# A graph network on one core: the gathers of six passes read their indices from the resident tile, and GpSimd's program for them is written out

## The chip, the core and the metric

The kernel runs on one core of a Trainium2 chip. A core has TensorE (PE in the profile; PEld is its weight load), VectorE (DVE), ScalarE (ACT), GpSimd (POOL) and SyncE (SP, which here only issues DMAs). All DMAs, whoever issues them, are moved by the core's 16 DMA engines. The metric is device time in microseconds (us) for the whole program, lower is better.

## What is computed

Four graph networks in a row over 100,000 nodes with 64 features and 50,000 edges that are sorted by destination, each followed by a sum with its input and a layer norm:

```
x = layernorm(x + gcn(x))          # two graph convolutions, relu(h[src]*norm summed by dst)
x = layernorm(x + appnp(x))        # 10 steps of h = 0.9 * sum_by_dst(h[src]) + 0.1 * h0
x = layernorm(x + mpnn(x))         # 3 layers: relu([x_dst, x_src, attr] @ Wm + b), summed by dst, update
x = layernorm(x + attention(x))    # softmax by dst over relu([x_src, x_dst] @ W.T + b)
```

Here `layernorm(v) = (v - mean) / sqrt(var + eps)` without scale or shift, and "sum by dst" is `segment_sum`. Only nodes that have an edge need the full graph work; the kernel therefore holds the state by edge.

## The kernel before, in words

The edges are padded to 51,200 and cut into NS = 50 blocks of 1,024. A block is two halves of 512 edges (`h`), and two blocks (`u` = 0, 1) make one iteration, so a pass over the edges is 25 iterations. The features lie on the partitions and edges on the free axis: rows 0 to 63 of a tile belong to the destination side, rows 64 to 127 to the source side. Sums by destination are scans (TENSOR_TENSOR_SCAN on DVE) along the edges.

The function `node_pass` is one such pass. It is called eight times: `first`, `gcn1`, `gcn2`, `appnp_end`, `update` twice, `attend`, `finish`. The six in the middle have a node table `tab` in HBM as input and gather from it; `appnp_pass`, which fills the middle of the program with nine passes of its own, has gathers of its own and is not touched. In an iteration of a gathering pass:

- GpSimd issues 16 indirect DMAs (8 for `u` = 0, then 8 for `u` = 1; QJ = 4), each of which gathers 128 rows of 64 floats into `G` by one column of indices. The index columns come from the small tile `I` (two buffers, one for each `u`), which is loaded from the resident index tile `idx_all` (`idx_src_gl` or `idx_src_gf`, whole in SBUF since the prologue). Before the 8 gathers of a `u` GpSimd waits for that index load (`idx`) and until the last content of this half of `G` was used (`flipped`).
- ScalarE issues these index loads: the first two ahead of its loop, the others at the head of iteration t for t+1, each after the gathers of its `u` in iteration t have landed (`got`). The last iteration stands outside the loop, without loads.
- TensorE transposes ("flips") `G` into `psT`, first the 8 blocks of `u` = 0, then the 8 of `u` = 1 (L1254); ScalarE copies the lower halves to `AG` (L1324). TensorE, ScalarE and VectorE then go through the layer (for `gcn1`: `Y` from `AG`, a matmul, relu, scaling, scan `ST`, transposes back L1291, copy `SR` L1367).
- In `spread_totals` VectorE spreads the sums of the pass before (`TOT`, loaded from `totT`) over the edges by a masked scan (L1399, L1406) for the iteration t+1.
- SyncE's queue is one list: in its loop it issues the loads of t and then the stores of t-1. A load waits until its buffer is free, a store until its data is made, and everything behind it in the list waits as well. The mask load `KW` of `maskw` waits for the scans of the iteration before.

Every wait goes through `hold`, which first waits for `begun` and then for the semaphores it is given; a count that depends on the loop's variable is first computed into a register. The stages `stage(...)` that surround a pass prepare and clear its semaphores on GpSimd. The index of a block is

```
def order(direction, t, u):
    return 2 * t + u if direction == "F" else (NS - 1 - u) - 2 * t
```

Of the kernel before, what the change touches and what calls it, by code (L numbers as in the profile page):

```python
# [27 lines left out]
P = 128  # L28
SUP = 1024
HALF = 512  # L30
QJ = HALF // P
NS = -(-N_EDGES // (2 * SUP)) * 2
# [12 lines left out]
def build(nc, x, src, dst, edge_attr, W1, b1, W2, b2, msg_w, msg_b, upd_w, upd_b,  # L45
          W_lin, b_lin, W_out, b_out, out):
    f32, f16, bf16, i32 = (mybir.dt.float32, mybir.dt.float16, mybir.dt.bfloat16, mybir.dt.int32)
# [56 lines left out]
    def hold(eng, *waits):  # L104

        values = []
        for i, (_, v) in enumerate(waits):
            if not isinstance(v, int):  # L110
                reg = wait_regs.get((eng.engine, i))
                if reg is None:
                    reg = wait_regs[eng.engine, i] = eng.alloc_register(f"wait_value{i}")
                eng.reg_mov(reg, v)  # L114
                v = reg
            values.append(v)
        eng.wait_ge(begun, 1)
        for (s, _), v in zip(waits, values):
            eng.wait_ge(s, v)  # L119
# [44 lines left out]
    def freed2(t, u, h):  # L164
        return 4 * t + 2 * u + h - 3 + CREDIT

    with ctx:
# [566 lines left out]
        def order(direction, t, u):  # L734

            return 2 * t + u if direction == "F" else (NS - 1 - u) - 2 * t
# [305 lines left out]
        def node_pass(kind, direction, tab_in=None, tab_out=None, tot_in=None, tot_out=None,  # L1042
# [27 lines left out]
            counts += ["cent", "sq", "var", "ln", "rs", "x"] if norm else []  # L1070
            counts += ["back", "read"] if kind != "attend" else []
            dmas = ["maskw", "state"]
            dmas += ["idx", "got"] if gather else []
            dmas += ["maskl", "tot"] if kind != "first" else []
            dmas += ["row"] if scaled else []
            dmas += ["nsrc"] if kind == "gcn2" else []
# [7 lines left out]
            with stage(counts, dmas, stores) as (block, S, sbt, pst):  # L1084
# [5 lines left out]

                TOT, AG = (two("TOT"), two("AG")) if kind != "first" else (None, None)
                if gather:
                    I = sbt("I", [P, 2, 2 * QJ], i32)
                    G = sbt("G", [P, 2, 2 * QJ, P])
                if skip:
                    XS = two("XS")
# [110 lines left out]
                def _(pool):  # L1207
                    if message:
                        nc.gpsimd.memset(AT[:], 0.0).then_inc(S["at_zero"], 1)
                    if gather:  # L1210

                        nc.gpsimd.memset(G[:], 0.0).then_inc(S["flipped"], 1)
                        pool.wait_ge(S["flipped"], 1 + CREDIT)
                        with pool.Fori(0, NS // 2) as t:
                            for u in range(2):
                                hold(pool, (S["idx"][u], t * 16 + 16), (S["flipped"], freed2(t, u, 1) + 1))
                                for q in range(2 * QJ):
                                    nc.gpsimd.indirect_dma_start(  # L1218
                                        out=G[:, u, q, D:P], out_offset=None, in_=tab[tab_in][:, :],
                                        in_offset=bass.IndirectOffsetOnAxis(ap=I[:, u, q:q + 1], axis=0),  # L1220
                                    ).then_inc(S["got"][u], 16)
                    if kind == "finish":
                        top = pool.to_reg(N_NODES - 1)
# [74 lines left out]
                def _(act):  # L1298

                    act.preload_act_table_set("natural_log_exp_and_others")  # L1300

                    def idx_load(t, u):
                        act.dma_start(I[:, u, :], idx_all[:, bass.DynSlice(order(direction, t, u) * (2 * QJ), 2 * QJ)]
                                      ).then_inc(S["idx"][u], 16)

                    def iteration(t, more):
                        def ac(name, o, i, func, b, needs, frees=(), store=None, scale=1.0, us=units):

                            for u, h in us:
# [2 lines left out]
                                nc.scalar.activation(o(u, h), i(u, h), func, bias=bias[:, b:b + 1], scale=scale  # L1312
                                                     ).then_inc(S[name], 1)

                        if more:
                            for u in range(2):

                                hold(act, (S["got"][u], t * (32 * QJ) + 32 * QJ))
                                idx_load(t + 1, u)
                        if gather:  # L1320
                            for u, h in units:

# [45 lines left out]
                                               psM[u][h][:, 0:QJ * D].rearrange("p (j d) -> p j d", d=D)).then_inc(S["read"], 1)  # L1368


                    if gather:
                        for u in range(2):
                            idx_load(0, u)
                    with act.Fori(0, NS // 2 - 1) as t:
                        iteration(t, gather)
                    iteration(NS // 2 - 1, False)

                @block.vector
                def _(dve):
# [177 lines left out]
```

## Time and profile before

| | |
|---|---|
| median of 3 runs | 11878.62 us (11875.64 to 11884.09) |
| the profiled execution: its own time | 11875.14 us |
| its span, first to last instruction | 11873.1 us |
| PE / DVE / ACT / POOL busy | 60% / 54% / 33% / 67% of the span |
| gathers of the six passes (L1218) | 2400, busy 2758.8 us |
| gathers of the APPNP passes (L832) | 3600, busy 3449.4 us |

The profile is one execution, taken by the hardware profiler. An engine's busy time leaves out waits, register work and the issuing of DMAs; for POOL a gather counts as busy while it makes its descriptors. A group of instructions is given by source line, engine, operation and tiles; behind the bar stand its busy time, the mean of one in ns, and the idle time of the engine ahead of them with what ended it. "issue" as a releaser means that the engine waited for nothing the profile shows. A wait for several semaphores is put down to the one that the profile takes for the last, so that "PE psT" at a gather can stand for the index load as well. The stretches of the six passes, by their gathers, begin at 1691 (`gcn1`), 2395 (`gcn2`), 7991 (`appnp_end`), 8723 and 9436 (`update`) and 10141 us (`attend`).

### The profile page before, as it was taken

To read this page: it belongs to the slowest core of one execution; us is meant where nothing else is said; L and a number is where in the kernel's file an instruction comes from. 1 tells how busy PE (TensorE), PEld (TensorE's weight loads), DVE (VectorE), ACT (ScalarE), POOL (GpSimd) and SP (SyncE) were. 2 spreads that over 40 slices of the span, in tenths; PEclk is the share of its full clock that TensorE was granted. 3 is DMA by queue.
4 is the path that set the end of the run, shared out by engine and by line. 5 is a ranking of instruction groups with operands and counts; after the bars stand their busy time and mean duration, and the time that the engine had idled before them with its cause. 6 is when DMAs were issued, how large, how long until landed. Compare 5 with 4: busy or idle time off the path is not lost. (4 is left out here: it accounts for less than half of the span.)

```text
span 11873.1 us, 166754 instructions
## 1 busy us (share of the span) xinstructions
PE 7168.0 (60%) x25619; PEld 4363.9 (37%) x25619; DVE 6405.3 (54%) x9958; ACT 3934.3 (33%) x7639; POOL 7968.1 (67%) x7620
## 2 busy tenths in 40 slices
PE   6711124466676767667676767527777777676444
PEld 3311112234454545444454545323334344332222
DVE  7811138878644444444444444437754444556887
ACT  1100012245433333333333333205433333454555
POOL 5767777756576767667676767666656566564555
PEclk9855555667676767677676767658778788888666
DMA  3233347777522222222222222337756666565222
GB/s 62 58 72 59 65 99 213 207 211 221 168 77 70 77 70 77 71 71 76 71 77 71 76 71 76 89 94 207 210 167 178 163 180 178 185 203 161 97 96 81
DMA packets 1097201, 1412.26 MB, mean 119 GB/s; under 512 B 473869, under 2 KB 721019, under 8 KB 1096760
## 3 DMA queue, kind: packets, MB, share of 16 engines
q1 hardware_dynamic: 678680, 1029.03, 28.8%
q0 software_dynamic: 243264, 233.94, 10.6%
q10 hardware_dynamic: 175200, 148.74, 4.0%
q14 instruction: 46, 0.38, 0.0%
q8 instruction: 11, 0.18, 0.0%
HBM read 879.18 MB, written 536.54 MB: 119 GB/s over the span
## 5 line engine op out<-in xcount | busy, mean ns | idle before, releaser
L832 POOL DMA_INDIRECT G<-tab,I x3600 | 3449.4, 958 | 1363.0 <-issue 1070.1
L1218 POOL DMA_INDIRECT G<-tab,I x2400 | 2758.8, 1149 | 1440.7 <-issue 754.8
L865 DVE TENSOR_TENSOR_SCAN ST<-K,ST,psT 64x512 f32<-64x512 bf16 x900 | 1144.1, 1271 | 565.9 <-PE psT L914 513.3
L914 PE MATMUL psT<-ident,M 128*64 128x128 f32 x3600 | 761.0, 368 | 846.9 <-issue 760.9
L914 PEld LDWEIGHTS psT<-ident,M 128*64 128x64 f32 x3600 | 506.7, 148 | 1076.0 <-issue 987.7
L1254 PE MATMUL psT<-ident,G 128*128 128x128 f32 x2400 | 501.3, 384 | 609.8 <-issue 416.8
L1228 POOL DMA_INDIRECT out_y<-SR,IO x400 | 545.5, 1364 | 411.1 <-issue 364.8
L847 DVE TENSOR_TENSOR M<-G,a_src 128x256 f32<-128x256 f32 x900 | 358.3, 424 | 824.6 <-DMA G<-tab,I 809.2
L1399 DVE SCALAR_TENSOR_TENSOR TOT<-KW,TOT 64x512 f32<-64x512 bf16 x500 | 324.9, 668 | 681.4 <-DMA TOT<-totT 679.8
L921 PE MATMUL psB<-ident,ST 64*128 64x64 f32 x3600 | 637.3, 310 | 56.6 <-issue 56.6
L1254 PEld LDWEIGHTS psT<-ident,G 128*128 128x128 f32 x2400 | 418.8, 202 | 675.5 <-issue 675.5
L1406 DVE TENSOR_TENSOR_SCAN AG<-KW,AG,TOT 64x512 f32<-64x512 bf16 x500 | 635.4, 1271 | 46.2 <-DVE AG L1406 24.4
L921 PEld LDWEIGHTS psB<-ident,ST 64*128 64x128 f32 x3600 | 499.0, 210 | 431.2 <-issue 431.2
L1436 DVE TENSOR_TENSOR_SCAN ST<-KW,ST,MG 64x512 f32<-64x512 bf16 (+1 forms) x400 | 513.4, 1284 | 147.9 <-ACT MG L1312 71.9
L1324 ACT COPY AG<-psT 64x512 f32<-64x512 f32 x600 | 308.0, 585 | 842.3 <-issue 419.1
L1001 ACT COPY SR<-psB 128x256 f32<-128x256 f32 x900 | 311.8, 371 | 801.5 <-PE psB L921 779.5
L668 PE MATMUL psF<-ident,GX 128*128 128x128 f32 x400 | 97.0, 424 | 775.1 <-DVE GX L706 415.8
L378 POOL DMA_INDIRECT G<-in_x,I x400 | 437.3, 1093 | 143.4 <-issue 131.8
L1312 ACT ACTIVATE MG<-psT,bias 128x512 f32<-128x512 f32 x500 | 340.4, 686 | 563.8 <-PE psT L1245 536.5
L1291 PE MATMUL psM<-ident,ST 64*128 64x64 f32 x2000 | 321.7, 304 | 299.3 <-DVE ST L1436 299.0
L881 DVE SCALAR_TENSOR_TENSOR Yr<-psC,Sr 128x250 f32<-128x250 f32 x200 | 83.7, 419 | 737.0 <-ACT Sr L995 737.0
L596 POOL DMA_INDIRECT T<-node_table,I x400 | 380.1, 950 | 124.5 <-issue 121.6
(233 smaller groups left out, 15697.0 us busy)
## 6 DMA issues: line engine op xcount, KB each, us to landing
tab<-SR ACTq DMA_DIRECT2D x450, 256.0 KB
X<-state_X SPq DMA_DIRECT2D x200, 512.0 KB, 6.3
G<-tab,I POOLq DMA_INDIRECT x6000
tab<-SR SPq DMA_DIRECT2D x300, 256.0 KB
TOT<-totT SPq DMA_DIRECT2D x300, 256.0 KB, 4.4
state_X<-XO SPq DMA_DIRECT2D x150, 512.0 KB
totT<-ST SPq DMA_DIRECT2D x250, 256.0 KB
K<-maskF SPq DMA_DIRECT2D x450, 128.0 KB, 2.9
```

Of the source, the lines that this page charges most:

```text
L378: nc.gpsimd.indirect_dma_start(out=G[:, u, q, 0:D], out_offset=None, in_=x[:, :], in_offset=bass.IndirectOffsetOnAxis(ap=I[:, u, q:q + 1], ...
L596: nc.gpsimd.indirect_dma_start(out=T[:, u, q, :], out_offset=None, in_=node_table[:, :], in_offset=bass.IndirectOffsetOnAxis(ap=I[:, u, 0, ...
L832: nc.gpsimd.indirect_dma_start(out=G[:, u, q, :], out_offset=None, in_=tin[:, :], in_offset=bass.IndirectOffsetOnAxis(ap=I[:, u, q:q + 1], ...
L847: nc.vector.tensor_tensor(M[:, q, :], G[:, u, q, :], a_src[:, bass.DynSlice(q0 + h * QJ, QJ)].unsqueeze(2).to_broadcast([P, QJ, D]), ALU.m ...
L865: nc.vector.tensor_tensor_scan(out=ST[:, u, h * HALF:(h + 1) * HALF], data0=K[:, u, h * HALF:(h + 1) * HALF], data1=psT[h][0:D, :], initia ...
L914: last = nc.tensor.transpose(psT[h][0:D, :].rearrange("f (p j) -> f j p", j=QJ)[:, j, :], M[:, h * QJ + j, :], ident[:])
L921: last = nc.tensor.transpose(psB[h][:, j * D:(j + 1) * D], ST[:, u, h * HALF:(h + 1) * HALF].rearrange("f (p j) -> f j p", j=QJ)[:, j, :], ...
L1218: nc.gpsimd.indirect_dma_start(out=G[:, u, q, D:P], out_offset=None, in_=tab[tab_in][:, :], in_offset=bass.IndirectOffsetOnAxis(ap=I[:, u, ...
L1228: nc.gpsimd.indirect_dma_start(out=out[:, :], out_offset=bass.IndirectOffsetOnAxis(ap=IO[:, u, q:q + 1], axis=0), in_=SR[:, u, q, :], in_o ...
L1254: last = nc.tensor.transpose(psT[u][h][:].rearrange("f (p j) -> f j p", j=QJ)[:, j, :], G[:, u, h * QJ + j, :], ident[:])
L1406: nc.vector.tensor_tensor_scan(out=along(AG[low, u, cols(h)]), data0=along(KL[low, u, cols(h)]), data1=along(TOT[low, u, cols(h)]), initia ...
L1436: nc.vector.tensor_tensor_scan(out=along(out_[part, u, cols(h)]), data0=along(mask[part, u, cols(h)]), data1=along(data(u, h)), initial=ca ...
```

## The change

In the six gathering passes the tile `I`, its loads, the semaphore `idx` and ScalarE's waits for `got` ahead of the loads are gone. The gathers take their index column straight from `idx_all`. Since that column must then be known when the program is built, GpSimd's loop over the iterations is written out: 25 times 16 gathers stand one after the other. ScalarE's last iteration no longer differs from the others and goes back into the loop.

```
-            dmas += ["idx", "got"] if gather else []
+            dmas += ["got"] if gather else []
...
-                        with pool.Fori(0, NS // 2) as t:
+                        for t in range(NS // 2):
                             for u in range(2):
-                                hold(pool, (S["idx"][u], t * 16 + 16), (S["flipped"], freed2(t, u, 1) + 1))
+                                c = order(direction, t, u) * (2 * QJ)
+                                hold(pool, (S["flipped"], freed2(t, u, 1) + 1))
                                 for q in range(2 * QJ):
                                     nc.gpsimd.indirect_dma_start(
                                         out=G[:, u, q, D:P], out_offset=None, in_=tab[tab_in][:, :],
-                                        in_offset=bass.IndirectOffsetOnAxis(ap=I[:, u, q:q + 1], axis=0),
+                                        in_offset=bass.IndirectOffsetOnAxis(ap=idx_all[:, c + q:c + q + 1], axis=0),
                                     ).then_inc(S["got"][u], 16)
...
-                    def iteration(t, more):
+                    def iteration(t):
...
-                        if more:
-                            for u in range(2):
-
-                                hold(act, (S["got"][u], t * (32 * QJ) + 32 * QJ))
-                                idx_load(t + 1, u)
...
-                    if gather:
-                        for u in range(2):
-                            idx_load(0, u)
-                    with act.Fori(0, NS // 2 - 1) as t:
-                        iteration(t, gather)
-                    iteration(NS // 2 - 1, False)
+                    with act.Fori(0, NS // 2) as t:
+                        iteration(t)
```

POOL's program at the start of `gcn2`, before: one iteration of the loop is all that stands there (ISA and REGISTER_ALU rows compute the counts to wait for).

```order
L1212 MEMSET G 128x2048
L1214 UNCONDITIONAL_BRANCH [waits flipped_3]
L1214 ISA
L1218 DMA G<-tab,I 128x64 [waits flipped_3,idx0_3,begun]
L1218 DMA G<-tab,I 128x64 x7
L114 ISA
L1218 DMA G<-tab,I 128x64 [waits flipped_3,idx1_3,begun]
L1218 DMA G<-tab,I 128x64 x7
L1214 REGISTER_ALU
L1214 COMPARE_AND_BRANCH
```

The same place now: each pair of rows is one block, and there are 50 such pairs in a pass.

```order
L1211 MEMSET G 128x2048
L1218 DMA G<-tab,idx_src_gf 128x64 [waits flipped_3,begun]
L1218 DMA G<-tab,idx_src_gf 128x64 x7
L1218 DMA G<-tab,idx_src_gf 128x64 [waits flipped_3,begun]
L1218 DMA G<-tab,idx_src_gf 128x64 x7
L1218 DMA G<-tab,idx_src_gf 128x64 [waits flipped_3,begun]
```

The waits for `idx0` and `idx1`, the register work and the branch are gone from POOL, and nothing has come between the gathers.

ACT's program at the head of an iteration of `gcn2`, before: the two loads for the next iteration, each behind its wait for landed gathers, and then the copies to `AG`.

```order
L1374 ISA
L1303 ISA [waits got0,begun]
L1303 DMA I<-idx_src_gf 128x8
L1303 ISA [waits got1,begun]
L1303 DMA I<-idx_src_gf 128x8
L114 ISA
L1324 COPY AG<-psT_3 64x512 [waits u1_3,flipped_3,begun]
L114 ISA
L1324 COPY AG<-psT_3 64x512 [waits u1_3,flipped_3,begun]
```

And now:

```order
L1362 ISA
L1315 COPY AG<-psT_3 64x512 [waits u1_3,flipped_3,begun]
L114 ISA
L1315 COPY AG<-psT_3 64x512 [waits u1_3,flipped_3,begun]
```

The first copy to `AG` is the first thing that ACT does in an iteration; it has moved ahead of two DMA issues and of the wait for `got1`. PE, DVE and SP have the same instructions in the same order as before.

## Rows read from the trace of the kernel before

**Rows 1.** Instruction groups of POOL, one window for each pass in order.

```profile
L1218 POOL DMA_INDIRECT G<-tab,I x400 | 513.4, 1284 | 162.1 <-issue 132.2 <-DMA I<-idx_src_gl 19.3 <-PE psT L1254 10.6
...
L1218 POOL DMA_INDIRECT G<-tab,I x400 | 473.1, 1183 | 285.5 <-PE psT L1254 136.9 <-issue 123.8 <-DMA I<-idx_src_gf 24.8
...
L1218 POOL DMA_INDIRECT G<-tab,I x400 | 441.2, 1103 | 252.7 <-issue 121.4 <-DMA I<-idx_src_gl 71.1 <-PE psT L1254 60.3
...
L1218 POOL DMA_INDIRECT G<-tab,I x400 | 439.7, 1099 | 233.0 <-issue 127.5 <-PE psT L1254 87.5 <-DMA I<-idx_src_gf 18.1
...
L1218 POOL DMA_INDIRECT G<-tab,I x400 | 441.5, 1104 | 229.4 <-issue 128.7 <-PE psT L1254 78.2 <-DMA I<-idx_src_gl 22.5
...
L1218 POOL DMA_INDIRECT G<-tab,I x400 | 449.9, 1125 | 277.9 <-DMA I<-idx_src_gf 152.9 <-issue 121.2 <-PE psT L1254 3.7
```

**Rows 2.** Waits (us, times, longest): gcn2, appnp_end, first update, attend.

```profile
DVE Y L1428 <- ACT AG L1324: 89.8, 23, 4.1
...
DVE XO L1428 <- ACT H L1312: 122.7, 66, 5.2
...
DVE TOT L1399 <- DMA TOT<-totT: 304.4, 22, 14.9
...
DVE TOT L1399 <- DMA TOT<-totT: 82.1, 22, 5.3
```

**Rows 3.** Timeline of one iteration's head in gcn2: start, us, engine.

```profile
2632.77 3.65 PE L1254 MATMUL psT<-ident,G 128*128 128x128 f32 x16
...
2633.38 1.35 ACTq L1303 DMA_DIRECT2D I<-idx_src_gf  x2
...
2635.01 2.07 ACT L1324 COPY AG<-psT 64x512 f32<-64x512 f32 x4 [1.80 <-PE psT L1254]
...
2635.79 0.69 DVE L1428 TENSOR_TENSOR Y<-AG,X 128x512 f32<-128x512 f32 x1 [3.89 <-ACT AG L1324]
```

**Rows 4.** Timeline, the head of gcn2's last iteration.

```profile
3156.15 0.58 ACT L1324 COPY AG<-psT 64x512 f32<-64x512 f32 x1 [0.73 <-PE psT L1254]
...
3156.93 0.69 DVE L1428 TENSOR_TENSOR Y<-AG,X 128x512 f32<-128x512 f32 x1 [2.82 <-ACT AG L1324]
```

**Rows 5.** Timeline of gcn1: its first gather, and 10 iterations later.

```profile
1691.28 0.95 POOL L1218 DMA_INDIRECT G<-tab,I  x1 [2.10 <-DMA I<-idx_src_gl]
...
1957.33 3.88 POOL L1218 DMA_INDIRECT G<-tab,I  x1 [1.19 <-issue]
1957.92 2.46 DVE L1428 TENSOR_TENSOR X<-X,R 128x512 f32<-128x512 f32 x4
```

**Rows 6.** Timeline of one iteration of the first update pass.

```profile
9013.49 1.94 PE L1254 MATMUL psT<-ident,G 128*128 128x128 f32 x8
...
9014.20 3.84 ACTq L1303 DMA_DIRECT2D I<-idx_src_gf  x2
...
9017.46 1.94 PE L1254 MATMUL psT<-ident,G 128*128 128x128 f32 x8 [2.03 <-issue]
...
9019.84 0.94 POOL L1218 DMA_INDIRECT G<-tab,I  x1 [5.21 <-PE psT L1254]
...
9022.00 1.28 SPq L1149 DMA_DIRECT2D TOT<-totT  x2
...
9026.64 1.28 DVE L1399 SCALAR_TENSOR_TENSOR TOT<-KW,TOT 64x512 f32<-64x512 bf16 x2 [14.01 <-DMA TOT<-totT]
```

**Rows 7.** Timeline, another iteration of that pass.

```profile
9104.44 0.94 POOL L1218 DMA_INDIRECT G<-tab,I  x1 [2.25 <-issue]
9105.69 0.94 POOL L1218 DMA_INDIRECT G<-tab,I  x1 [0.30 <-issue]
...
9129.69 1.94 PE L1254 MATMUL psT<-ident,G 128*128 128x128 f32 x8 [6.87 <-issue]
```

**Rows 8.** DMA queues, 590 us of that pass: packets, MB, share.

```profile
q0 software_dynamic: 11113, 11.40, 10.0%
q10 hardware_dynamic: 6053, 0.17, 0.6%
```

More of the change, by code:

```diff
@@ L1092, in node_pass @@
                 if gather:
-                    I = sbt("I", [P, 2, 2 * QJ], i32)
                     G = sbt("G", [P, 2, 2 * QJ, P])
@@ L1300, in _ @@
                     act.preload_act_table_set("natural_log_exp_and_others")
-                    def idx_load(t, u):
-                        act.dma_start(I[:, u, :], idx_all[:, bass.DynSlice(order(direction, t, u) * (2 * QJ), 2 * QJ)]
-                                      ).then_inc(S["idx"][u], 16)
-                    def iteration(t, more):
+                    def iteration(t):
                         def ac(name, o, i, func, b, needs, frees=(), store=None, scale=1.0, us=units):
```

## The prediction

> **What bounds the kernel now.** No engine is full over the span (POOL 67%, PE 60%, DVE 54%), so I read the six passes one by one: first POOL's instruction groups in a window for each pass, then the waits of DVE in the middle of each, then the timeline of single iterations.
>
> POOL's groups [rows 1] give each pass's length as busy plus idle: 675.5 us for `gcn1`, 758.6 for `gcn2`, 693.9 for `appnp_end`, 672.7 and 670.9 for the two `update`, 727.8 for `attend`. The smallest gap between two gathers is 0.30 us [rows 7], so 399 gaps are 120 us. Idle time above that is 42 us in `gcn1` and 110 to 166 us in the other five. Only `gcn1` is thus near to being bound by its gathers. Who sets the pace in the others stands in the waits of DVE [rows 2], each over 22 or 23 iterations. In `gcn2` DVE waits once an iteration, 89.8 / 23 = 3.9 us, for the first copy to `AG`. In `appnp_end` it waits for ACT's norm (`H`), not for `AG`. In the first `update` it waits 304.4 / 22 = 13.8 us an iteration for the landing of `TOT`, and in `attend` 82.1 / 22 = 3.7 us for the same.
>
> **gcn2: ACT's two issues stand in front of the copy that DVE waits for.** In an iteration from the middle [rows 3] PE starts its 16 flips at 2632.77, ACT issues the two index loads from 2633.38 for 1.35 us, copies to `AG` at 2635.01, and DVE begins at 2635.79 after 3.89 us of waiting. Both `got` had landed by then, since PE flips all 16 blocks without a break: what costs here is the issuing, not the wait. The trace has the changed order already: the last iteration has no loads, and there DVE's same wait is 2.82 us [rows 4]. The difference is 1.07 us. Behind this DVE operation the other engines follow at once, so the whole iteration moves. 24 of 25 iterations have the loads: 24 x 1.07 = 25.7, I take 26 us. Bounds: 0, if another input of DVE (such as `TOT`) came late by just this, and 24 x 1.35 = 32, if the whole issue time were won.
>
> **gcn1: GpSimd waits for an index that is late.** ACT holds at `got1` and issues the load only then; the gather ten iterations into the pass starts after a gap of 1.19 us [rows 5], where 0.30 would do. 675.5 less 513.4 busy and 119.7 of smallest gaps leaves 42.4 us. Three times in each pass, about every 112 gathers, the queue makes a pause of its own like the 2.25 us one [rows 7], which the change doesn't touch: 3 x 1.95 = 6. Recoverable is 36, of which 0 to 1.8 is the first gather's 2.10 us wait [rows 5], counted below. Gathers are dearer here than in `update`, 1284 against 1099 ns [rows 1]: one of them took 3.88 us, and four multiplications of DVE lay beside it [rows 5]. That is 74 us over 400 gathers. If POOL is active for 80% of the pass instead of 76%, this grows by some 4 us. So 36 - 1 - 4 = 31 us. Lower bound 10 (the flips of `u` = 0 come late and take the place of the index wait), upper 36.
>
> The Trainium skill ("SBUF — State Buffer", section "SBUF: two separate sides") says that DVE and GpSimd share a port pair as an exclusive lock, and that whichever starts first keeps it. That speaks against this change: gathers that now run without a break could hold up DVE. In the row it was the gather that paid, while DVE's four took 2.46 us, 0.61 each. By the row the term is 31; by the rule, if DVE paid the 4 us instead and DVE then set the pace, it would be about 27. I stay with the row.
>
> **update, twice: earlier gathers that nobody waits for.** [rows 6] is one iteration. PE flips `u` = 0 at 13.49 (us after 9000) until 15.43; ACT issues the first index load at 14.20, but the gathers start at 19.84, after a wait of 5.21. Without the load they can start from about 15.8 (15.43, a gap of 0.30 and the wait's own steps), that is up to 4 us earlier; I reckon with 3.6, and PE will not idle 2.03 ahead of the flips of `u` = 1 (17.46). But DVE works on nothing of this: it waits until 26.64 for `TOT`, which SP issued at 22.00. SP's list puts this load behind the mask load that waits for the last scans, and behind six stores; the scans in turn wait for DVE's spreading of `TOT`. This loop closes without `G`, `idx` or `AG`. What is left are the iterations with a pause of the gather queue: after one of these PE idles 6.87 ahead of the flips [rows 7] against 2.03. That is 4.8 us late, of which I let 1.4 reach the end (0 to 4.8): 3 a pass, 4 us each, 8 for both. `attend` has the same loop through `TOT`: 0 (PE gets `AG` about 1 us earlier, and DVE waits longer for `TOT` instead). `appnp_end`: the same three late iterations, 4 us; the cover is DVE's spreading, which ends after the copies to `AG`, and if it were not there, each iteration would give about 1 us, 24 in all.
>
> **What the change adds.** The earlier gathers share the DMA engines with SP's stores and `TOT`. The software queue took 10.0% of 590 us for 347 gathers [rows 8], 0.17 us each of all 16 engines, and the index loads 0.6%, 0.16 us an iteration. At most three more gathers ahead of `TOT`'s landing are 0.51 - 0.16 = 0.35 us an iteration; as the whole train of 16 moves, its tail leaves the same stretch, so I take 0 (bounds 0 to 0.35, 25 us over the 72 iterations of `update` and `attend`). In `gcn2` DVE's slack ahead of its other loads is not in a row, which is in the lower bound above. Start of a pass: the first gather waits no more for its index, 0 to 1.8 us each, six times; I take 4. Straight code in place of a loop: the order of instructions shows nothing between the gathers, so I keep the 0.30 us.
>
> **Sum.** 31 + 26 + 8 + 0 + 4 + 4 = 73. The profiled execution took 11875.1; 11802 comes out. The median of the runs lies 3.5 us above that execution: 11806, 0.6% faster.
>
> **Rivals.**
> (a) *The gathers do bound the later passes.* Then PE's idle time ahead of the flips of `u` = 1 counts. A buffer of `G` is filled one iteration and used the next, so a start that is 3.6 us earlier would shorten an iteration by half of that, 1.8; 24 iterations are 43 us for each such pass. One pass: 11763; all four: about 11645. For it: POOL's waits of 60 to 153 us for flips and index loads in each [rows 1]. Against it: the waits of DVE for other things [rows 2]. 0.13.
> (b) *The gain is covered or given back by traffic.* `gcn1` gives 10, `TOT` lands 0.35 us later: 73 - 21 - 25 = 27, 11852. For it: the DMA engines are what `TOT` waits on. 0.20.
> (c) *Slower: the written-out program is not delivered in time.* 2400 gathers in straight code must be fetched, where a loop of 16 was run 25 times; no row of the trace shows gathers in straight code. Only `gcn1` has no slack. If the gap there went from 0.30 to 0.60 us, 400 x 0.30 = 120 us would be lost against 73 won: 11926. From 0.54 us on the kernel is slower by more than 0.2%, as 97 / 400 = 0.24. Against it: each gather occupies POOL for 0.95 us or more. 0.05. The Trainium skill ("Runtime: NRT & Kernel Launch", section "Instruction fetch mechanics") holds that an engine fetches the next block while it runs the present one, at a mostly hidden cost, and that it is taken branches that break this. By that rule (c) does not occur, and the sum stays.
>
> **How the numbers follow.** The forecast has 0.62, with a range of its own of 11770 to 11845 from the bounds: `gcn1` 26 to 36, `gcn2` 15 to 32, the others -10 to +35. The range reaches to (a) with one pass and to (b): 11763 to 11860; outside of it are most of (c) and the stronger half of (a). 0.2% is 24 us and about what a measurement tells from no change. Faster than 11855 are the forecast, (a) and half of (b): 0.85; within 0.2% 0.10; slower 0.05.
>
> **What would show it.** DVE's wait for `AG` in `gcn2` near 2.8 us, with a pass about 26 us shorter; POOL's gathers in `gcn1` with gaps of 0.30 at every change of `u`, idle time of some 128 us where 162.1 stands; in `update` the same 27 us per iteration though gathers start about 2.7 us after the flips, PE without the idle time ahead of `u` = 1, and DVE still waiting 13 to 14 us for `TOT`. I am wrong if an `update` pass gets shorter by over 20 us, if the mean of a gather or its gap rises in `gcn1`, or if `TOT` lands later.

## The result, and the profile after

| | us |
|---|---|
| before, median of 5 runs beside those of after | 11884.09 (11875.64 to 11889.35) |
| after, median of 5 runs | 11815.74 (11809.82 to 11823.07) |
| ratio of after to before | 0.9945, 95% interval 0.9930 to 0.9959 |
| profiled execution of after, its span | 11814.37, 11812.6 |

The kernel is 0.55% faster, 68 us where 73 were forecast. That the sum lies so near is luck: several of its terms were wrong, in ways that cancel, so the reader should look at the passes and not at the total.

GpSimd's gathers in the six passes in order, busy us and mean ns of one, then idle time and what ended it. These rows of after answer to [rows 1].

```profile
L1218 POOL DMA_INDIRECT G<-tab,idx_src_gl x400 | 529.6, 1324 | 129.1 <-issue 125.2 <-PE psT L1254 3.6 <-POOL G L1211 0.3
...
L1218 POOL DMA_INDIRECT G<-tab,idx_src_gf x400 | 472.4, 1181 | 250.4 <-PE psT L1254 129.6 <-issue 120.5 <-POOL G L1211 0.3
...
L1218 POOL DMA_INDIRECT G<-tab,idx_src_gl x400 | 446.7, 1117 | 240.7 <-PE psT L1254 120.9 <-issue 119.6 <-POOL G L1211 0.3
...
L1218 POOL DMA_INDIRECT G<-tab,idx_src_gf x400 | 434.6, 1087 | 225.0 <-issue 120.5 <-PE psT L1254 104.3 <-POOL G L1211 0.3
...
L1218 POOL DMA_INDIRECT G<-tab,idx_src_gl x400 | 427.7, 1069 | 237.2 <-issue 120.7 <-PE psT L1254 116.2 <-POOL G L1211 0.3
...
L1218 POOL DMA_INDIRECT G<-tab,idx_src_gf x400 | 461.5, 1154 | 268.7 <-PE psT L1254 149.2 <-issue 119.2 <-POOL G L1211 0.3
```

No row names an index load as releaser any more. In `gcn1` the idle time fell from 162.1 to 129.1 us, as forecast, but the gathers themselves grew from 513.4 to 529.6 us: half of the gain went there.

Busy plus idle of this group ends with the last gather, and after the change the gathers run earlier within an iteration. It overstates the gain of the later passes. I therefore measure a pass from VectorE's memset of `ST` at its head to that of the next stage. The timeline of after has these for `gcn1`, `gcn2` and the stage behind it:

```profile
1681.57 0.06 DVE L1370 MEMSET ST<- 128x1 f32 x1 [8.77 <-PEq L143]
...
2370.85 0.06 DVE L1370 MEMSET ST<- 128x1 f32 x1 [10.05 <-PEq L143]
...
3135.32 0.06 DVE L839 MEMSET ST<- 64x1 f32 x1 [9.22 <-PEq L143]
```

So `gcn1` took 689.3 us and `gcn2` 764.5. The table has these lengths for the kernels of this study. Its first row is the mean of four profiles in which ScalarE loads the indices and GpSimd waits for them (before, `e1`, `e2`, `e7`), with their lowest and highest; the second is the mean of after and of its repeat `e10`. "nine" are the nine `appnp_pass` stages together, which no kernel changes.

| | gcn1 | gcn2 | nine | appnp_end | update 1 | update 2 | attend |
|---|---|---|---|---|---|---|---|
| as before, 4 profiles | 707.6 (702.6-712.0) | 797.2 (795.7-799.0) | 4803.3 (4796.2-4808.3) | 733.9 (732.5-734.9) | 710.0 (709.1-712.3) | 705.6 (703.3-706.8) | 771.5 (768.4-773.2) |
| after, 2 profiles | 692.5 | 762.8 | 4807.3 | 729.9 | 693.9 | 700.1 | 776.0 |
| difference | -15.1 | -34.4 | +4.0 | -4.0 | -16.1 | -5.5 | +4.5 |
| `e3` loads stay on ScalarE, unused | 683.6 | 795.0 | 4801.0 | 731.2 | 699.3 | 700.7 | 778.4 |
| `e12` those loads behind the copies | 690.9 | 762.0 | 4804.1 | 729.7 | 690.6 | 699.5 | 781.9 |
| `e4` update and attend as before | 694.6 | 760.3 | 4798.8 | 730.0 | 706.7 | 706.3 | 774.8 |
| `e6` `X<-X,R` between the others | 663.0 | 764.1 | 4801.2 | 730.7 | 697.6 | 701.1 | 779.7 |
| `e5` `X<-X,R` in another form | 693.3 | 761.4 | 4803.2 | 729.0 | 695.9 | 701.2 | 777.8 |
| `e8` attend alone as before | 685.1 | 764.9 | 4810.2 | 730.7 | 694.2 | 699.8 | 772.9 |
| `e9` `e6` and `e8` together | 662.9 | 762.1 | 4808.6 | 730.7 | 693.0 | 700.7 | 774.0 |
| `e11` later gathers | 687.6 | 761.4 | 4808.9 | 729.8 | 778.4 | 780.4 | 770.3 |

The six passes give 15.1 + 34.4 + 4.0 + 16.1 + 5.5 - 4.5 = 70.6 us, against 68 us between the medians. The range in the first row tells how far one profile can be read: some 5 us to either side in `gcn1`, 2 to 3 in the others. In all eight kernels whose `gcn1` is the one of after or differs only in ScalarE's loads or the instruction's form, that pass took 683.6 to 695.6 us, 690.0 in the mean, so its gain is 15 to 18 us. The nine untouched stages are 13.3 us longer in after's profile than in the first one of before, and 12.1 us longer in a repeat of before itself: that is scatter.

**gcn2.** The head of an iteration of after, timeline, where [rows 3] had one of before:

```profile
2661.66 3.65 PE L1254 MATMUL psT<-ident,G 128*128 128x128 f32 x16
...
2662.82 0.58 ACT L1315 COPY AG<-psT 64x512 f32<-64x512 f32 x1 [0.73 <-PE psT L1254]
...
2663.61 0.69 DVE L1415 TENSOR_TENSOR Y<-AG,X 128x512 f32<-128x512 f32 x1 [2.82 <-ACT AG L1315]
```

ScalarE begins its copy 1.16 us after the flips begin (2.24 before), and VectorE waits 2.82 us, exactly as in the one iteration of before without loads [rows 4]. It does so in 22 of the 23 iterations of the window below; the first of them waits 6.7 us.

**update 1.** One iteration of after beside [rows 6]:

```profile
9018.16 3.65 PE L1254 MATMUL psT<-ident,G 128*128 128x128 f32 x16
...
9020.87 0.94 POOL L1218 DMA_INDIRECT G<-tab,idx_src_gf  x1 [5.80 <-PE psT L1254]
...
9026.18 1.28 SPq L1148 DMA_DIRECT2D TOT<-totT  x2
```

The gathers begin 2.7 us after the flips, where it was 6.35, and PE flips all 16 blocks without the 2.03 us of idle time in between. VectorE still waits for `TOT`. Its waits in the same four passes (us in total, times, longest) are these, with `attend` last; they answer to [rows 2]:

```profile
DVE Y L1415 <- ACT AG L1315: 68.7, 23, 6.7
...
DVE XO L1415 <- ACT H L1308: 128.0, 66, 5.2
...
DVE TOT L1386 <- DMA TOT<-totT: 298.7, 22, 14.3
...
DVE TOT L1386 <- DMA TOT<-totT: 115.6, 21, 7.0
```

For `TOT` it is 13.6 us an iteration in `update 1` (13.8 before), in `attend` 5.5 (3.7 before).

### The profile page after: what moved, and what is told of

It is laid out like the page before. It is cut to its first block and busy times, and to the rows that moved or that the text cites. A ratio compares the mean times of both kernels' runs of the same rounds, so it can differ in the third digit from the quotient of the medians.

```text
span 11812.6 us, 164926 instructions
## 1 busy us (share of the span) xinstructions
PE 7092.5 (60%) x25619; PEld 4343.0 (37%) x25619; DVE 6403.3 (54%) x9958; ACT 3970.6 (34%) x7639; POOL 7989.1 (68%) x7620
## 5 line engine op out<-in xcount | busy, mean ns | idle before, releaser
L832 POOL DMA_INDIRECT G<-tab,I x3600 | 3462.8, 962 | 1365.9 <-issue 1075.6
L1218 POOL DMA_INDIRECT G<-tab,idx_src_gf x1200 | 1368.6, 1140 | 744.1 <-PE psT L1254 383.1
L1218 POOL DMA_INDIRECT G<-tab,idx_src_gl x1200 | 1404.0, 1170 | 607.0 <-issue 365.5
L1423 DVE TENSOR_TENSOR_SCAN ST<-KW,ST,MG 64x512 f32<-64x512 bf16 (+1 forms) x400 | 513.5, 1284 | 128.7 <-ACT MG L1308 48.1
L1315 ACT COPY AG<-psT 64x512 f32<-64x512 f32 x600 | 339.0, 582 | 572.3 <-PE psT L1254 570.9
L1291 PEld LDWEIGHTS psM<-ident,ST 64*128 64x128 f32 x2000 | 270.9, 210 | 579.0 <-issue 579.0
```

The source lines that it names most:

```text
L832: nc.gpsimd.indirect_dma_start(out=G[:, u, q, :], out_offset=None, in_=tin[:, :], in_offset=bass.IndirectOffsetOnAxis(ap=I[:, u, q:q + 1], ...
L1218: nc.gpsimd.indirect_dma_start(out=G[:, u, q, D:P], out_offset=None, in_=tab[tab_in][:, :], in_offset=bass.IndirectOffsetOnAxis(ap=idx_all ...
L1291: last = nc.tensor.transpose(psM[u][h][:, j * D:(j + 1) * D], tile[part, u, cols(h)].rearrange("f (p j) -> f j p", j=QJ)[:, j, :], ident[p ...
L1423: nc.vector.tensor_tensor_scan(out=along(out_[part, u, cols(h)]), data0=along(mask[part, u, cols(h)]), data1=along(data(u, h)), initial=ca ...
```

## The experiments

**`e1`: the kernel before, once more.**

> The kernel before, once more and unchanged. It tells what a stage's length is worth as evidence. If the nine appnp_pass stages, which the change doesn't touch and which came out 13.3 us longer in sum after it, are longer by chance, they differ here from the first profile of before by as much. If the change moved them (other addresses in SBUF or DRAM, another place of the code), they are here within 3 us in sum of the first profile. gcn1, gcn2, update1 and attend within 3 us of their 703.5... lengths each if those are to be compared at all.

The nine stages: 4808.3 us against 4796.2 in the first profile of before and 4809.5 in after's. Their difference is scatter and no effect of the change. `gcn1` came out 6.9 us longer than the first time, so the last sentence of the expectation did not hold, and single profiles of `gcn1` are read with 5 us of doubt below.

**`e2`: before, with GpSimd's program written out and nothing else.** This is the test of rival (c).

```diff
-                        with pool.Fori(0, NS // 2) as t:
+                        for t in range(NS // 2):
```

> Before, with only GpSimd's loop written out; the index tile, ScalarE's loads and GpSimd's wait for them stay. If straight-line code on GpSimd costs fetches that delay gathers (a rival of the prediction), this is slower than before by some 10 to 60 us. By my theory the fetches are ahead of the gathers and the wait for the index load is what counts: within 0.15% of before (11866 to 11902), gcn1 and gcn2 within 3 us of before.

11885.07 us against 11883.52, ratio 1.0000 (0.9991 to 1.0009). Straight code costs nothing here that a measurement to 0.1% can see, and gives nothing either. In after's `gcn1` the gap between two gathers is 0.30 us as in the loop. The Trainium skill ("Runtime: NRT & Kernel Launch", section "Instruction fetch mechanics") states that the fetch of the next block is mostly hidden and that a taken branch breaks it where its target lies outside the two blocks at hand; the run agrees on the first. The 24 branches a pass that went away here are worth nothing that this measurement can see; whether their target lay inside, no run shows.

**`e3`: after, with ScalarE's waits and loads kept, into a tile that nobody reads.**

The two first loads ahead of the loop and the last iteration outside it are back as well, and GpSimd waits for all loads once, behind its last gather.

```diff
...
+                        if more:
+                            for u in range(2):
+                                hold(act, (S["got"][u], t * (32 * QJ) + 32 * QJ), (S["idx"][u], t * 16 + 16))
+                                idx_load(t + 1, u)
                         if gather:
...
```

> After, with ScalarE still waiting for the gathers and loading the indices into a tile that nobody reads; GpSimd reads the resident tile and doesn't wait. It parts the two halves. My theory: gcn1's gain is GpSimd's missing wait, so gcn1 keeps its 15 us (gap at each change of u 0.30 us); gcn2's gain (33 us) is ScalarE's shorter way to the AG copy, so DVE's wait for AG in gcn2 goes back from 2.82 us to 3.9 an iteration and gcn2 gives back 25 to 33 us; the update passes keep their gain if it comes from gathers that start earlier. Total about 11845. Rival: the gain in gcn2 too comes from earlier gathers, then gcn2 keeps it and the time is within 5 us of after.

11842.13 us, ratio 0.9962 (0.9948 to 0.9975). The change falls into two halves. `gcn2` is back at 795.0 us, so its gain is ScalarE's alone; `gcn1` (683.6) and `update 2` (700.7) keep theirs and `update 1` (699.3) keeps 11 of its 16 us, so these come from GpSimd's half. In `gcn1` the two halves touch: with ScalarE's loads back the pass is the shortest of the eight, and its gathers are busy for less than in after (515.6 against 529.6 us), for a reason that the section on long gathers gives. The rows of `e3` in `gcn2` show the two loads ahead of the copy and the long wait again, with gathers that no longer depend on them:

```profile
2671.36 3.65 PE L1257 MATMUL psT<-ident,G 128*128 128x128 f32 x16
2672.03 1.43 ACTq L1306 DMA_DIRECT2D I<-idx_src_gf  x2
2673.74 2.04 ACT L1327 COPY AG<-psT 64x512 f32<-64x512 f32 x4 [1.94 <-PE psT L1257]
2674.52 0.69 DVE L1431 TENSOR_TENSOR Y<-AG,X 128x512 f32<-128x512 f32 x1 [4.03 <-ACT AG L1327]
```

Its group of GpSimd in `gcn1`:

```profile
L1219 POOL DMA_INDIRECT G<-tab,idx_src_gl x400 | 515.6, 1289 | 137.6 <-issue 131.6 <-PE psT L1257 5.7 <-POOL G L1212 0.3
```

**`e12`: `e3`, with those waits and loads moved behind ScalarE's four copies.** It asks whether the loads cost by their number or by their place.

> e3 (GpSimd reads the resident tile, ScalarE still loads indices that nobody reads) with ScalarE's two loads and their waits moved behind the four AG copies. In e3 gcn2 was 795.4 us against 764.7 after. If the place of the loads ahead of the first AG copy is the cost, gcn2 is back at 762 to 770 here with the same number of loads, and the total within 8 us of e10. If the loads' traffic or ScalarE's time for them is the cost, gcn2 stays at 785 to 796.

11805.83 us, ratio 0.9933 (0.9919 to 0.9946), `gcn2` 762.0 us. All loads are still issued, and `gcn2` has its whole gain. It is the place ahead of the first copy that cost 34 us, not the traffic and not ScalarE's time for issuing:

```profile
2663.88 3.65 PE L1257 MATMUL psT<-ident,G 128*128 128x128 f32 x16
2665.04 0.58 ACT L1322 COPY AG<-psT 64x512 f32<-64x512 f32 x1 [0.73 <-PE psT L1257]
2665.82 0.69 DVE L1431 TENSOR_TENSOR Y<-AG,X 128x512 f32<-128x512 f32 x1 [2.82 <-ACT AG L1322]
...
2667.97 1.27 ACTq L1306 DMA_DIRECT2D I<-idx_src_gf  x2
```

**`e4`: the change in `gcn1`, `gcn2` and `appnp_end` alone.** The loop, the index tile and the loads come back for `update` and `attend`.

> The change in gcn1, gcn2 and appnp_end alone; update1, update2 and attend stay as before. If the stage lengths of the one profile are right, update1 and update2 (18.4 and 5.0 us shorter) and attend (5.1 longer) are worth 18 us together: the time is 11834. If the update passes' gain was chance (they wait for TOT either way, 13 to 14 us an iteration), it is within 5 us of after's 11815.7.

11830.78 us, ratio 0.9955 (0.9941 to 0.9968). `update 1` is at 706.7 and `update 2` at 706.3, both near before's mean, and the total is 3 us from the 11834 expected: the gain of the update passes is real and belongs to the change in them. `attend` came out at 774.8, between the four profiles of before (up to 773.2) and the two of after (from 775.5).

**What makes a gather take 4.1 us.** In after's `gcn1` the median gather takes 1084 ns and the longest 4115. The timeline of one such gather, with what VectorE does beside it:

```profile
1729.50 1.27 DVE L1393 TENSOR_TENSOR_SCAN AG<-KW,AG,TOT 64x512 f32<-64x512 bf16 x1 [0.20 <-DVE AG L1393]
1730.48 4.11 POOL L1218 DMA_INDIRECT G<-tab,idx_src_gl  x1 [0.30 <-issue]
...
1730.70 2.46 DVE L1415 TENSOR_TENSOR X<-X,R 128x512 f32<-128x512 f32 x4
...
1733.09 0.68 DVE L1415 TENSOR_TENSOR Y<-AG,X 128x512 f32<-128x512 f32 x1
1733.86 0.69 DVE L1415 TENSOR_TENSOR Y<-Y,R 128x512 f32<-128x512 f32 x1
```

Four `X<-X,R` and a `Y<-AG,X` follow each other without a gap until 1733.77. There VectorE pauses for 0.09 us, and the gather ends 0.8 us later, at 1734.59. 22 of the 400 gathers of this pass are over 2.5 us long, nearly one in each iteration, all of this pattern and all of 4.10 to 4.12 us. Before the change there were 23, 18 of them between 3.2 and 3.9 us, like the one in [rows 5]: there `Y<-AG,X` still waited for its `AG`, so the run without a gap ended after the four. In the other five, of 4.15 to 4.30 us, `AG` had come in time. The change made `AG` ready in time in nearly every iteration, and thereby made the run, and the gather beside it, longer by one operation. `e3` bears this out: with ScalarE's loads ahead of the copies again, 13 of its 20 long gathers take 3.5 us; in `e12`, with the loads behind, all but one of 23 are back at 4.1. Three experiments on this:

**`e5`: after, `X<-X,R` in another form of instruction.**

```diff
-    ve("v0", tt(at(X), at(X), at(R), ALU.mult), [], [], ["state", "row"])
+    ve("v0", stt(at(X), at(X), 1.0, at(R), ALU.mult, ALU.mult), [], [], ["state", "row"])
```

> After, with gcn1's X<-X,R written as SCALAR_TENSOR_TENSOR (times 1.0, times R; the same values) where it was TENSOR_TENSOR. In the trace of after 22 of gcn1's gathers take 4.1 us, and each of them begins just as four X<-X,R and a Y<-AG,X run on VectorE without a gap, and ends after the first gap. Theory A: only TENSOR_TENSOR with two operands in SBUF keeps GpSimd out, so with this form the 4.1 us gathers are gone, the mean gather falls from 1324 to some 1150 ns, gcn1 is 25 to 45 us shorter and the total is 11770 to 11790. Theory B: any instruction of VectorE does, as long as the next one begins without a gap: gathers of 4.1 us stay, 11816. Theory C: VectorE has nothing to do with it (the long gather is DMA or descriptors): they stay too, and so they do in the next run.

11812.52 us, ratio 0.9940 (0.9926 to 0.9954), no different from after. 22 long gathers are still there, and theory A fell (the theories are those of the expectation above):

```profile
1736.33 4.12 POOL L1218 DMA_INDIRECT G<-tab,idx_src_gl  x1 [0.30 <-issue]
1736.56 2.46 DVE L1411 SCALAR_TENSOR_TENSOR X<-X,R 128x512 f32<-128x512 f32 x4
1738.95 0.68 DVE L1415 TENSOR_TENSOR Y<-AG,X 128x512 f32<-128x512 f32 x1
1739.71 0.69 DVE L1415 TENSOR_TENSOR Y<-Y,R 128x512 f32<-128x512 f32 x1
```

**`e7`: before, with the same other form.**

> Before, with gcn1's X<-X,R as SCALAR_TENSOR_TENSOR alone. By theory A the gathers of 3.2 to 4.2 us, one in nearly every iteration, are gone here too: mean gather from 1284 to about 1150 ns, gcn1 15 to 35 us shorter than before's 701 to 710, total 11845 to 11870. With e5 it gives what the change is worth in gcn1 when no gather is held up: I predicted 31 us (e7's gcn1 less e5's gcn1 would be near that); if VectorE sets the pace in both, it is under 10.

11885.97 us, ratio 1.0002 (0.9992 to 1.0011), mean gather 1288 ns. It confirms `e5` and, since the long gathers did not go, tells nothing on the question of its last sentence.

**`e6`: after, each `X<-X,R` moved ahead of its own `Y<-AG,X`.** The same operations; only the order differs.

```diff
-                        if kind == "gcn1":
-                            ve("v0", tt(at(X), at(X), at(R), ALU.mult), [], [], ["state", "row"])
                         if kind in ("gcn1", "gcn2"):
                             for one in units:
+                                if kind == "gcn1":
+                                    ve("v0", tt(at(X), at(X), at(R), ALU.mult), [], [], ["state", "row"], us=[one])
```

> After, with each X<-X,R of gcn1 moved just ahead of its own Y<-AG,X, which waits for it: no two TENSOR_TENSOR run without a gap, the work is the same. Theories A and B: the longest gather falls to about 1.9 us and gcn1 is 20 to 40 us shorter (less than with the other form, since VectorE has four more small gaps in an iteration): 11775 to 11800. Theory C: no change but for VectorE's gaps, 11816 to 11825.

11788.26 us (11783.13 to 11793.73), ratio 0.9920 (0.9906 to 0.9934). `gcn1` takes 663.0 us, 29.5 less than after's mean. `Y<-AG,X` now waits 0.23 us for its `X`, and at that gap the gather beside it ends; the longest of the pass is 1870 ns. First its timeline, then its group of GpSimd in `gcn1`:

```profile
1911.02 1.70 POOL L1218 DMA_INDIRECT G<-tab,idx_src_gl  x1 [0.30 <-issue]
1911.24 0.66 DVE L1415 TENSOR_TENSOR X<-X,R 128x512 f32<-128x512 f32 x1
1912.13 0.69 DVE L1415 TENSOR_TENSOR Y<-AG,X 128x512 f32<-128x512 f32 x1 [0.23 <-DVE X L1415]
```

```profile
L1218 POOL DMA_INDIRECT G<-tab,idx_src_gl x400 | 495.5, 1239 | 137.5 <-issue 134.1 <-PE psT L1254 3.0 <-POOL G L1211 0.3
```

Theory C fell: what VectorE does, and in which order, sets the length of the gather. 34 us less of gathers (529.6 to 495.5) gave 29 us.

Theory B, any unbroken run, is left of the three, but it is too wide as it was written. In after's `gcn2` a gather begins beside three `Y<-XS,H` that follow each other without a gap, 0.69 us each and also with two inputs in SBUF:

```profile
2669.16 1.89 DVE L1411 SCALAR_TENSOR_TENSOR Y<-XS,H 128x512 f32<-128x512 f32 x3
2669.59 1.07 POOL L1218 DMA_INDIRECT G<-tab,idx_src_gf  x1 [0.30 <-issue]
```

It ends at 2670.66, 0.8 us after the first of the three, while VectorE works on until 2671.05. All 21 gathers of that pass that waited at such a place were let go after one operation, and so were the 12 beside `XO<-H,R` in `gcn1` itself. The long hold is shown for the run of `X<-X,R` behind a scan; what sets this run apart from the others is open.

The Trainium skill ("SBUF — State Buffer", sections "Who interferes with whom" and "SBUF: two separate sides") states that a VectorE instruction with two inputs in SBUF contends with a GpSimd instruction that reads SBUF, and that the one that comes second is blocked until the other's instruction ends. `X<-X,R` has two such inputs in either form, which fits `e5`. By that rule alone a gather would be held up for one instruction, 0.69 us. The gathers beside `Y<-XS,H` and `XO<-H,R` agree with it; the 22 of `gcn1` were held up through five, and there the measurement decides.

**`e8`: after, with `attend` as before.**

> After, with attend as before (loop, index tile, loads by ScalarE). attend was 5.1 us longer after the change in one profile (and 7.1 and 3.8 in two others). If gathers that start 3.6 us earlier make VectorE's wait for TOT longer there (82.1 us in 22 before, 115.6 in 21 after), attend is back at 765 to 770, and the total 5 us below after: 11811. If ScalarE's earlier AG copy or chance made the difference, attend stays at 772 to 776.

11803.21 us (11800.27 to 11818.25), ratio 0.9934 (0.9920 to 0.9949). `attend` took 772.9 us, 3 less than in after but not the 765 to 770 expected. The total alone doesn't part it from after, since the intervals overlap.

**`e11`: after, with later gathers in `update` and `attend`.** GpSimd also waits for the last copy to `AG` of the iteration before.

```diff
+    late = [(S["agg_s"], freed2(t, 1, 1))] if kind in ("update", "attend") else []
-    hold(pool, (S["flipped"], freed2(t, u, 1) + 1))
+    hold(pool, (S["flipped"], freed2(t, u, 1) + 1), *late)
```

> After, with GpSimd in update1, update2 and attend also waiting for the last AG copy of the iteration before: its gathers start some 1.5 to 2 us later after the flips, with no load on ScalarE. If the start of the gathers is what gives the update passes their gain and attend its loss, part of both goes back: update1 5 to 10 us longer than in e10, update2 2 to 4 longer, attend 2 to 5 shorter. If it is ScalarE's loads that made the difference (their wait ahead of the AG copies, or their traffic), all three stay as in e10.

11974.33 us, ratio 1.0079 (1.0065 to 1.0092). I had expected 5 to 10 us in `update 1` and got 84.5 (778.4 less 693.9), and 80.3 in `update 2`. The wait closes a loop: the last copy needs the gathers of `u` = 1, and they now can't start until the copy of the iteration before. The timeline of one iteration of `e11`:

```profile
9027.15 1.94 PE L1255 MATMUL psT<-ident,G 128*128 128x128 f32 x8 [8.88 <-issue]
...
9029.17 0.58 ACT L1316 COPY AG<-psT 64x512 f32<-64x512 f32 x1 [0.27 <-PE psT L1255]
...
9029.96 1.30 DVE L1387 SCALAR_TENSOR_TENSOR TOT<-KW,TOT 64x512 f32<-64x512 bf16 x2 [13.63 <-DMA TOT<-totT]
9030.54 0.94 POOL L1219 DMA_INDIRECT G<-tab,idx_src_gf  x1 [7.22 <-ACT AG L1316]
```

PE waits 8.88 us for blocks of `u` = 1, and an iteration takes 30.0 us where it was 26.8. VectorE's wait for `TOT` is 13.63 us here too: it looks the same in a pass bound by gathers as in one that isn't.

In `attend`, where PE's flips come later than the gathers' landing, the same wait only starts the gathers 3.8 us after the flips, not 1.8 (medians), and the pass took 770.3 us. Where gathers in `attend` start late (the four of before, `e4`, `e8`, `e9`, `e11`) it took 768.4 to 774.8 us; where they start at 1.8 (after, `e10`, `e3`, `e5`, `e6`, `e12`) 775.5 to 781.9. Earlier gathers thus cost `attend` some 5 us, with ScalarE's loads (`e3`, `e12`) or without. The traces tell how. SyncE issues the load of `TOT` 10.0 to 10.3 us after the flips begin in all of these (means of 23 iterations of each profile, like the next ones). From there until VectorE, which waits for it, goes on, it is 5.40 to 5.61 us with late gathers and 5.72 to 5.98 with early ones: `TOT` lands 0.3 to 0.4 us later when gathers run beside its load. In an iteration of after against before VectorE waits 1.83 us more for `TOT` and 1.57 less for ScalarE's `H`, and the iteration is 0.21 us longer.

The same holds in the update passes: 4.46 to 4.51 us in the four of before and 4.67 to 4.69 in the two of after for `update 1`, 4.34 to 4.42 and 4.66 to 4.72 for `update 2`, and 4.14 to 4.24 in `e11`, where the gathers start 13 us after the flips. There, however, SyncE gets to this load sooner when the gathers are early: 8.0 us after the flips instead of 8.4 to 8.5 in `update 1`, 8.2 to 8.3 instead of 8.4 to 8.5 in `update 2`. What is left of that is 0.3 us an iteration in `update 1` and nothing in `update 2`. Why SyncE gains more in the first is open.

**`e9`: `e6` and `e8` together, a version meant to beat both kernels, and `e10`: after again, beside it.**

> e6 and e8 together: gcn1's X<-X,R between the other operations, and attend as before the change. The two touch different stages, so gains should add: 27 us (e6 against after) and 4 to 8 us (attend at 770 and not at 775): 11780 to 11785, below both kernels and e6. If e8's gain was chance, 11788.

> The kernel after, unchanged, on the chip and in the hour of the others of this group, for its stage lengths: by what e5, e6 and e8 left alone, gcn1 688 to 692, gcn2 762 to 765, update1 694 to 698, update2 700 to 702, attend 773 to 777; total 11810 to 11823.

`e9` took 11785.78 us (11777.56 to 11798.05), ratio 0.9916 (0.9902 to 0.9929), and `e10` 11815.14 (11809.75 to 11823.17), ratio 0.9939 (0.9925 to 0.9952). `e9` is 29 us faster than after beside it, without overlap of their runs, and the fastest kernel of this study. Nearly all of it is the new order in `gcn1`; that `e9` also beats `e6` (11788.26) is not shown.

## Why the prediction was right, and where it was not

**gcn1, forecast 31, measured 15.** The mechanism of the gain was right: GpSimd no longer waits for an index (gaps of 0.30 us, idle time 129.1 where about 128 was forecast), and `e3` keeps the gain with ScalarE's loads in place. The step that failed is "this grows by some 4 us", the price of gathers beside VectorE's work. It was 16.2 us (513.4 to 529.6). I had scaled the 74 us of [rows 5]'s kind with the share of time in which GpSimd is busy. That left out that the length of the run without a gap changes too: the long gathers went from 3.70 to 4.11 us in the mean, 85.0 to 90.4 us in all. The rest of the growth, 428.4 to 439.3 us, lies in the other 378 gathers, whose mean rose from 1136 to 1162 ns; `e3` has this part as well (1161 ns), so it comes with GpSimd's half of the change. The prediction named a risen mean gather as a sign that it was wrong, and the mean rose from 1284 to 1324 ns. It also had 10 us as this term's lower bound and 26 in the range; the measured 15 lies between them. `e6` shows the size: with the run broken up, the gathers take 495.5 us and the pass 663.0.

**gcn2, forecast 26, measured 34.** The place, the 1.07 us and the last iteration as a model of the new order all held: the wait went from 3.90 to 2.82 us. But 34 lies above even the upper bound of 32. The term is too small since ScalarE's delay was paid a second time, further down. `H`, which VectorE takes next, comes from ScalarE behind the four copies. VectorE's idle time ahead of that operation was 12.5 + 1.1 = 13.6 us in the 21 iterations of a window of before, 0.65 each, and 5.5 + 1.2 = 6.7 in 22 of after, 0.30 each. Over the 22 iterations from the second on it is 0.66 and 0.25. These took 30.71 us each before and 29.10 after, 1.61 less, of which the first wait is 1.09 and the second 0.41. 24 times 1.61 would be 39; the pass gained less because its first and last iteration came out 1.7 and 2.1 us longer, which no term has and no run explains. The rows of before, then those of after:

```profile
DVE Y L1424 <- ACT H L1312: 12.5, 39, 0.5
...
DVE Y L1424 <- issue: 1.1, 2, 0.5
```

```profile
DVE Y L1411 <- issue: 5.5, 22, 0.3
...
DVE Y L1411 <- ACT H L1308: 1.2, 3, 0.7
```

In `e3`, with the loads back, the same wait for `H` is 10.6 us.

**update, forecast 8, measured 21.6.** The iterations behave as forecast: 26.8 us, and VectorE waits 13.6 us for `TOT`. The step that failed is "What is left are the iterations with a pause of the gather queue": the last iteration was in no term. It loads no `TOT` for a next one, so nothing hides the late gathers in it. In the first profile of before PE stood idle 5.56 us ahead of the last flips of `update 1`, and the iteration took 28.0 us; after the change it took 20.1. In the mean of the four profiles of before and of six with the update passes of after (after, `e5`, `e6`, `e8`, `e9`, `e10`) the last iteration went from 27.8 to 21.4 us in `update 1` and from 24.5 to 20.6 in `update 2`, together 10 us. The term that was there, the pauses, has the right size by these means, though not for its reason: 22 iterations in the middle went from 598.5 to 590.2 us in `update 1` and from 596.3 to 595.4 in `update 2`, 9 us together against 8. That `update 1` has nearly all of it goes with SyncE's earlier load of `TOT` (`e11`), not with pauses, of which both passes have three. The last flips of `update 1`, first before, then after:

```profile
9394.05 1.94 PE L1254 MATMUL psT<-ident,G 128*128 128x128 f32 x8
...
9401.54 1.94 PE L1254 MATMUL psT<-ident,G 128*128 128x128 f32 x8 [5.56 <-issue]
```

```profile
9339.81 3.30 PE L1254 MATMUL psT<-ident,G 128*128 128x128 f32 x16
```

Rival (a), that gathers bound these passes, did not occur at its size of 43 us, but the claim "This loop closes without `G`" was too strong: `e11` shows that the gathers had only a few us of slack behind a wait of 13.6.

**attend, forecast 0, measured a loss of 4.5.** "VectorE waits longer for `TOT` instead" was right (82.1 to 115.6 us), the zero was not. The step that failed is "as the whole train of 16 moves, its tail leaves the same stretch, so I take 0": `TOT` lands 0.3 to 0.4 us later after its issue, which is the 0.35 of the upper bound, and the prediction had named this too as a sign that it was wrong. In `update 1` the earlier issue outweighs it, in `update 2` it cancels it, in `attend` nothing does. **appnp_end, forecast 4, measured 4.0**, for a reason that no run tested, and **the starts of the passes, forecast 4,** lie in the passes' lengths and were not measured apart. **Straight code, forecast 0:** shown by `e2` to 0.1%. **Traffic, forecast 0:** for the index loads shown by `e12` in `gcn2`, where all of them remain and cost nothing; for the gathers beside `TOT` it was not 0, as said.

Added up: 15.1 + 34.4 + 21.6 - 4.5 + 4.0 = 70.6 against 73. Against the forecast, `gcn1` lacks 16, `attend` 4.5 and the separate term for the starts 4; `gcn2` and `update` bring 22 more; that these cancel is luck. Rival (b) had `gcn1` at 10, nearer than my 31, and `TOT` 0.35 us later, which is what the traces show; what it lacked were the gains in `gcn2` and in the last iterations, and SyncE's earlier load in `update 1`.

## What to carry to other kernels

A small DMA issue costs by its place: behind the copy that another engine waits for, the same loads cost nothing (`e12`), ahead of it 34 us. Where gathers on GpSimd bound a stage, look for single gathers that are several times as long as the others, and at the run of VectorE beside them; putting a dependent operation in between can end it (`e6`, 29 us for a changed order). A change that removes a wait on VectorE can lengthen such a run. A long wait for a load doesn't show that another engine has slack of that length: read the last iteration of a pass, in which this load is missing.

## What the runs showed of the hardware

In `gcn1` a gather on GpSimd that is under way when VectorE goes from a scan into its run of `X<-X,R` doesn't end until VectorE pauses: 4.10 to 4.12 us beside five operations, 3.3 to 3.9 beside four, 1.70 where 0.23 us part the first from the next (`e6`), and 0.95 with nothing beside it. It is the same for `TENSOR_TENSOR` and `SCALAR_TENSOR_TENSOR`, and VectorE loses nothing: its four `X<-X,R` take 2.46 us beside the held gather, 0.61 each, and 2.46 in the last iteration, where no gather runs. It is no rule for every run without a gap: beside `Y<-XS,H` in `gcn2` all 21 gathers were let go after one operation. Which runs hold a gather is open.

Gathers that start 2 to 4 us earlier make the load of `TOT` land 0.2 to 0.4 us later, counted from its issue: 5.4 to 5.6 us against 5.7 to 6.0 in `attend`.
